# A quantised MLP as a pipeline over six tiles, and the indirect transfers' bound held in a register

**Profile.** One profiled execution on the slowest core, in us unless ns is written; L12 is line 12 of the kernel. 1 busy time (PEld: TensorE's weight loads), 2 busy tenths in 40 slices (PEclk: granted clock), 3 DMA queues, 4 the chain that ended last, 5 costly groups with the idle time before them and its releaser, 6 DMA issues. The chain is left out here.

```text
span 2692.3 us, 32226 instructions
## 1 busy us (share of the span) xinstructions
PE 2187.0 (81%) x10180; PEld 1528.1 (57%) x10180; DVE 1476.1 (55%) x2387; ACT 1047.2 (39%) x2332; POOL 1125.1 (42%) x897
## 2 busy tenths in 40 slices
PE   7896529957899999999774499879997999827996
PEld 5565317735555555555443278645664667625774
DVE  5465404454999999999966445431244256421223
ACT  3213103317888888888722333211221033311210
POOL 1200455532989898898841010040143045232111
PEclk9696659957999999999985669679895889858997
DMA  7003123340111111111100000310121000231112
GB/s 262 11 1 78 42 73 108 88 138 32 48 48 48 48 48 48 48 48 48 48 1 24 0 12 2 82 42 7 46 65 57 1 1 1 50 128 47 35 34 78
DMA packets 73269, 136.45 MB, mean 51 GB/s; under 512 B 12809, under 2 KB 60056, under 8 KB 68181
## 3 DMA queue, kind: packets, MB, share of 16 engines
q1 hardware_dynamic: 59030, 108.90, 13.4%
q0 software_dynamic: 14080, 25.53, 2.8%
HBM read 91.14 MB, written 46.28 MB: 51 GB/s over the span
## 5 line engine op out<-in xcount | busy, mean ns | idle before, releaser
L1748 POOL TENSOR_TENSOR mamba_seen<-mamba_state,mamba_c_all 128x774 f32<-128x774 f32 x256 | 440.8, 1740 | 85.6 <-DVE mamba_state L2045 82.0
L2045 DVE TENSOR_TENSOR_SCAN mamba_state<-mamba_decay,mamba_inject_ps 128x774 f32<-128x774 f32 x256 | 450.0, 1758 | 1.9 <-ACT mamba_decay L1954 1.9
L1828 PE MATMUL mamba_y_ps<-mamba_seen,bimamba_ident 128*128 128x387 f32 x1024 | 376.2, 489 | 1.6 <-POOL mamba_seen L1748 1.5
L1954 ACT ACTIVATE mamba_decay<-mamba_dt,mamba_A 128x256 f32<-128x256 f32 x768 | 329.6, 499 | 10.6 <-DVE mamba_state L2045 9.0
L2031 DVE TENSOR_TENSOR mamba_inject_ps<-mamba_dtu,mamba_b_ps 128x774 f32<-128x774 f32 x256 | 248.0, 969 | 23.0 <-PE mamba_b_ps L1814 13.8
L1828 PEld LDWEIGHTS mamba_y_ps<-mamba_seen,bimamba_ident 128*128 128x128 f32 x1024 | 176.7, 192 | 86.5 <-POOL mamba_seen L1748 3.9
L2699 POOL TENSOR_TENSOR collab_keys<-collab_k_all,collab_mixing 108x1548 f32<-108x1548 f32 (+1 forms) x32 | 89.8, 2826 | 143.3 <-issue 85.1
L1364 DVE COPY geluexp_mlp_turned<-geluexp_mlp_turned_ps 128x768 f32<-128x768 f32 x40 | 38.3, 958 | 174.7 <-PE geluexp_mlp_turned_ps L1288 174.7
L1814 PE MATMUL mamba_b_ps<-mamba_parts,bimamba_sel 128*128 128x258 bf16 x256 | 71.9, 281 | 62.3 <-DVE mamba_inject_ps L2031 58.7
L1246 POOL DMA_INDIRECT geluexp_z<-geluexp_mlp_sent_rows,geluexp_mlp_rows x40 | 38.9, 972 | 189.0 <-DVE geluexp_mlp_sent_rows L1372 183.7
L1279 PE MATMUL geluexp_mlp_hid_ps<-geluexp_up,geluexp_mlp_xt 96*128 x320 | 111.8, 492 | 0.1
(11 more groups left out here) (683 smaller groups left out, 4835.4 us busy)
## 6 DMA issues: line engine op xcount, KB each, us to landing
mamba_c_all<-mamba_c SPq DMA_DIRECT2D x32, 1032.0 KB, 5.5
grouped_xs<-embed_empty SPq DMA_DIRECT2D x1, 7760.0 KB, 27.5
grouped_mlp_rows<-grouped_xs SPq DMA_DIRECT2D x20, 388.0 KB, 3.3
grouped_x_tok<-grouped_z SPq DMA_DIRECT2D x16, 384.0 KB, 6.4
geluexp_up<-in_geluexp_up SPq DMA_DIRECT2D x1, 4608.0 KB, 25.7
geluexp_down<-in_geluexp_down SPq DMA_DIRECT2D x1, 4608.0 KB, 36.2
shared_xs<-embed_empty SPq DMA_DIRECT2D x1, 3880.0 KB, 35.0
geluexp_xs<-embed_empty SPq DMA_DIRECT2D x1, 3880.0 KB, 41.4
```

The lines of the kernel that those rows point to most:

```text
L1748: pool.tensor_tensor(seen[:, s % SEEN_BUFS].rearrange("p (c n) -> p c n", c=IC), state[:, s % STATE_BUFS].rearrange("p (c n) -> p c n", c=IC),
L1828: mm = pe.matmul(y_ps[:, i, 0:PART], ident[:], seen[:, s % SEEN_BUFS, i * PART:(i + 1) * PART], start=False, stop=(n == STATES - 1))
L1954: ins = act.activation(decay[:, buf, c, :, a:b], by_item(dt[:, t % 2])[:, c, :, a:b], ACT.Exp, scale=A[:, back(t), c, n:n + 1])
L2045: dve.tensor_tensor_scan(flat[0], flat[1], flat[2], 0.0, ALU.mult, ALU.add).then_inc(sem["scanned"], 1)
```

**Timings so far.**

| | us |
|---|---|
| median of 3 runs | 2691.65 |
| lowest and highest run | 2690.6, 2694.68 |
| profiled execution, its own time | 2694.29 |
| its span, first to last instruction | 2692.3 |
| stretch of the quantised MLP's block in it | 1446.07 to 1552.84 |

**Task.**

```python
def _quant_act(x, alpha_a):
    a = alpha_a.mean()
    return round_pass(jnp.clip(x / a, QN, QP))
def _quant_w(w, alpha_w):
    return round_pass(jnp.clip(w / alpha_w[:, None], QN, QP))
xq = _quant_act(x0, alpha_a1)
wq1 = _quant_w(w1, alpha_w1)
x1 = jnp.einsum('bsd,hd->bsh', xq, wq1)
x1 = x1 * alpha_w1 * alpha_a1.mean() + b1
x1 = jax.nn.gelu(x1, approximate=False)
x1 = jnp.clip(x1, -10.0, 10.0)
hq = _quant_act(x1, alpha_a2)
wq2 = _quant_w(w2, alpha_w2)
x2 = jnp.einsum('bsh,dh->bsd', hq, wq2)
x2 = x2 * alpha_w2 * alpha_a2.mean() + b2
```

**Modification.** Two things are changed.

First, the bound of the indirect transfers. `held_bound` sets a register once, and the transfers of that stage take it: in `scatter_rows` once per scatter, in `expert_blocks` once ahead of the loop over blocks.

```diff
+def held_bound(pool, name, bound):
+    register = pool.alloc_register(name)
+    pool.reg_mov(register, bound)
+    return pool.snap(register, min_val=0, max_val=bound)
+
-def scatter_rows(pool, x_tok, pos, xs, k, scattered):
-    last_place = xs.shape[0] - 1
+def scatter_rows(pool, name, x_tok, pos, xs, k, scattered):
+    last_place = held_bound(pool, f"last_place_{name}", xs.shape[0] - 1)
...
+                last_row = held_bound(pool, f"last_row_{name}", k * T - 1)
                 for b in range(NB):
...
-                        in_=sent_rows[:, b % RING, :], in_offset=None, bounds_check=k * T - 1,
+                        in_=sent_rows[:, b % RING, :], in_offset=None, bounds_check=last_row,
```

```diff
+    UP = 4
...
             @block.gpsimd
             def _(pool):
-                pool.memset(ones[:], 1.0).then_inc(ones_ready, 1)
+                pool.memset(ones[:], 1.0).then_inc(sem["ones_ready"], 1)
+                pool.wait_ge(sem["step_ready"], 1)
+                for t in range(TILES):
+                    if t >= 2:
+                        pool.wait_ge(sem["up_done"], (t - 1) * K)
+                    pool.tensor_scalar(xs[:, t % 2], xn[:, :, cols(t)], inv_a[0:HALF, 0:1], HIGH, ALU.mult,
+                                       ALU.min).then_inc(sem["xs_step"], 1)
+                    pool.wait_ge(sem["xs_step"], 2 * t + 1)
+                    pool.tensor_scalar(xs[:, t % 2], xs[:, t % 2], LOW, ROUND, ALU.max, ALU.add).then_inc(
+                        sem["xs_step"], 1)
+                    pool.wait_ge(sem["xs_step"], 2 * t + 2)
+                    pool.tensor_scalar(xq[:, t % 2], xs[:, t % 2], ROUND, None, ALU.subtract).then_inc(
+                        sem["xq_ready"], 1)
...
+                def up(t):
+                    pe.wait_ge(sem["xq_ready"], t + 1)
                     for k in range(K):
+                        index = t * K + k
+                        if index >= UP:
+                            pe.wait_ge(sem["g_ready"], index - UP + 1)
...
+                def down(t):
+                    pe.wait_ge(sem["gq_ready"], t + 1)
+                    if t:
+                        pe.wait_ge(sem["y_ready"], 2 * t)
...
+                pe.wait_ge(sem["w1_ready"], 1)
+                up(0)
+                for t in range(TILES):
+                    if t + 1 < TILES:
+                        up(t + 1)
+                    if t == 0:
+                        pe.wait_ge(sem["w2_ready"], 1)
+                    down(t)
...
             def _(act):
-                act.wait_ge(ready, 1)
+                act.wait_ge(sem["scales_ready"], 2)
...
+                gelu(0)
+                for t in range(TILES):
+                    if t + 1 < TILES:
+                        gelu(t + 1)
+                    copy_out(t)
...
             def _(dve):
...
+                dve.wait_ge(sem["mean_done"], 1)
                 link(dve.tensor_scalar(step_a[:, 0:1], mean_ps[:, 0:1], 1.0 / D, None, ALU.mult))
                 link(dve.tensor_scalar(step_a[:, 1:2], mean_ps[:, 1:2], 1.0 / HID, None, ALU.mult))
                 link(dve.reciprocal(inv_a[:], step_a[:]))
-                link(dve.tensor_scalar(xs[:], xn[:], inv_a[0:HALF, 0:1], None, ALU.mult))
-                quantise(xq[:], xs[:])
-                dve.nop().then_inc(ready, 1)
+                dve.nop().then_inc(sem["step_ready"], 1)
+                dve.wait_ge(loaded, 128)
+                dve.tensor_scalar(scale1[:], hid_cols[:, 0], step_a[:, 0:1], None, ALU.mult).then_inc(
+                    sem["scales_ready"], 1)
+                dve.tensor_scalar(scale2[:], out_cols[:, 0], step_a[0:HALF, 1:2], None, ALU.mult).then_inc(
+                    sem["scales_ready"], 1)
+                link(dve.reciprocal(inv_w1[:], step_w1[:]))
+                link(dve.tensor_tensor(w1[:], w1[:], inv_w1[:].unsqueeze(1).broadcast_to([HALF, 2, HID]), ALU.mult))
+                quantise(w1q[:], w1[:])
+                dve.nop().then_inc(sem["w1_ready"], 1)
+                link(dve.reciprocal(inv_w2[:], step_w2[:]))
+                link(dve.tensor_tensor(w2[:], w2[:], inv_w2[:].unsqueeze(1).broadcast_to([128, K, D]), ALU.mult))
+                quantise(w2q[:], w2[:])
+                dve.nop().then_inc(sem["w2_ready"], 1)
...
+                for t in range(TILES):
+                    quantise_hidden(t)
+                    if t:
+                        add_tile(t - 1)
+                add_tile(TILES - 1)
```

More of the change, by code:

```diff
@@ L2189, in quantised_mlp, with cols @@
         mean_ps = st.ps("mean_ps", [128, 2])
-        up_ps = st.ps("up_ps", [128, 2, 512])
+        up_ps = st.ps("up_ps", [128, UP, 512])
         y_ps = st.ps("y_ps", [HALF, 2, 512])
[L2192 to L2202, removed]
+        names = ("ones_ready mean_done chain step_ready w2_ready w1_ready scales_ready xs_step xq_ready up_done "
+                 "g_ready g_step gq_ready down_done y_ready h_ready").split()
+        sem = {n: st.sem(n) for n in names}
+        def cols(t):
+            return slice(t * TILE, (t + 1) * TILE)
         with st.block() as block:
@@ L2210, in _ @@
                 pe.wait_ge(loaded, 128)
-                pe.wait_ge(ones_ready, 1)
+                pe.wait_ge(sem["ones_ready"], 1)
                 for i, steps_in in enumerate((step_a1, step_a2)):
@@ L2216, in _ @@
                                        start=(j == 0), stop=(j == n - 1))
-                mm.then_inc(mean_done, 1)
-                pe.wait_ge(ready, 1)
-                def step(t, first):
+                mm.then_inc(sem["mean_done"], 1)
+                def up(t):
+                    pe.wait_ge(sem["xq_ready"], t + 1)
                     for k in range(K):
-                        if not first or k >= 2:
-                            pe.wait_ge(g_ready, t * K + k - 1)
+                        index = t * K + k
+                        if index >= UP:
+                            pe.wait_ge(sem["g_ready"], index - UP + 1)
@@ L2224, in step @@
                         for j in range(2):
[L2225 to L2230, removed]
+                            mm = pe.matmul(up_ps[:, index % UP, 0:TILE], w1q[:, j, k * 128:(k + 1) * 128],
+                                           xq[:, t % 2, j, :], start=(j == 0), stop=(j == 1))
@@ L2234, in step @@
                                            start=(k == 0), stop=(k == K - 1))
-                    mm.then_inc(down_done, 1)
-                steps(pe, TILES, step)
+                    mm.then_inc(sem["down_done"], 1)
+                pe.wait_ge(sem["w1_ready"], 1)
[6 more added lines that the diff above has]
+                    down(t)
@@ L2239, in _, with gelu @@
             @block.scalar
             def _(act):
-                act.wait_ge(ready, 1)
-                def step(t, first):
-                    if not first:
-                        act.wait_ge(gq_step, 3 * t)
+                act.wait_ge(sem["scales_ready"], 2)
+                def gelu(t):
+                    if t >= 2:
+                        act.wait_ge(sem["gq_ready"], t - 1)
                     for k in range(K):
[L2247 to L2252, removed]
-                    for m in range(2):
-                        act.activation(y[:, m, :], y_ps[:, m, 0:TILE], ACT.Identity, bias=out_cols[:, 1, m:m + 1],
-                                       scale=scale2[:, m:m + 1]).then_inc(y_ready, 1)
@@ L2257, in _, with copy_out @@
-                steps(act, TILES, step)
+                        index = t * K + k
+                        act.wait_ge(sem["up_done"], index + 1)
+                        act.activation(g[:, t % 2, k, :], up_ps[:, index % UP, 0:TILE], ACT.Gelu,
+                                       bias=hid_cols[:, 1, k:k + 1], scale=scale1[:, k:k + 1]).then_inc(
+                                           sem["g_ready"], 1)
+                def copy_out(t):
+                    act.wait_ge(sem["down_done"], t + 1)
+                    if t >= 2:
+                        act.wait_ge(sem["h_ready"], t - 1)
+                    for m in range(2):
+                        act.activation(y[:, t % 2, m, :], y_ps[:, m, 0:TILE], ACT.Identity, bias=out_cols[:, 1, m:m + 1],
+                                       scale=scale2[:, m:m + 1]).then_inc(sem["y_ready"], 1)
@@ L2305, in _ @@
-                steps(dve, TILES, step)
+                dve.nop().then_inc(sem["step_ready"], 1)
[5 more added lines that the diff above has]
+                link(dve.reciprocal(inv_w1[:], step_w1[:]))
```

64 lines of the change are left out of this document (28 added, 36 removed).

**Forecast.** A serial chain, no engine, was taken to bound the quantised MLP. Stage -19.2, register -0.2 and clears +0.3 summed to about -19, from the 2691.65 median to 2672 us; range 2650 to 2686.

**Effect.** Change in run time: -1.1%.

The median went from 2691.61 to 2660.3 us (2657.15 to 2665.35 in 4 runs), a ratio of 0.9885 with a 95% interval of [0.9873, 0.9897]: 31 us faster, where 19 were forecast. The profiled execution took 2658.45 us, with a span of 2656.7.

A forecast was written before the change was run, and what follows sets the result against it.

The forecast's parts named there:

- Direction and bound: Quantised MLP: no engine bounds it but a serial chain of 13.6 us a tile, to be shared by two tiles.
- Set-up: Ahead of the tiles: second weight and input leave DVE's path, so PE starts at 1461.4, 6.1 us earlier.
- Tiles: Pipelined MLP tiles: chain over two tiles 6.8 us, PE 7.3, DVE 6.1; 7.1 us each taken.
- The pass on POOL: Input quantising on POOL: 18 passes of 96 x 688, all taken at 1.95 us; two-operation bounds 1.4 to 3.9.
- The step that failed: MLP tiles: 15 POOL passes hold DVE 26.2 us together; less 6.1 slack, about 20 us lengthen the stage.
- the exclusion: POOL and DVE passes in SBUF: one waits for the other to finish, with about 0.2 us of start-up overlapping.
- The second step that failed: POOL's input tiles: 9.6 us each, done near 1506, before PE wants the last, so POOL's delay costs nothing.
- the sum without collisions: Whole MLP stage with POOL never holding DVE: last add ends at 1513.4, a gain of 39.3 us.
- Register and clears: Indirect transfers' bound in a register: scatters gain nothing, block loop 0.2 us; five more semaphores to clear add 0.3 us.
- The free port: Rival: POOL does not hold DVE's quantising passes; gain 39.3 us, so 2652; chance 0.20.
- The dearer pass: Rival: POOL's two-operation passes cost more, 10 us per extra us; 2682 at 2.9 us; chance 0.27.
- The slower outcome: Rival: POOL's two-operation pass at 4.5 us or more, +6.5 or 2698, and PE fed late; chance 0.04.

The follow-up runs named there:

- the two-input run: Kernel before the change plus 24 idle POOL two-input TENSOR_TENSOR additions beside the tiles' chain; one run, 2688.59 us, stage 113.9.
- the one-input run: Kernel before the change plus 24 idle POOL TENSOR_SCALAR passes (max, add) beside the tiles' chain; one run, 2698.09 us, stage 113.8.
- The run with ACT's scaling: Changed kernel, but ACT multiplies all six input tiles by `inv_a` up front and POOL makes two passes a tile; 2649.74 us, ratio 0.9854.
- the last run: Changed kernel with ACT scaling, three DVE hidden passes, earlier reciprocal and table load, and input passes on DVE, none on POOL; 2634.98 us, ratio 0.9799.

**Why the prediction was right, and where it wasn't.**

*Direction and bound.* Right: the stage was a chain, and sharing it between two tiles gives the gain. With POOL out of the way the pipeline alone takes the stage from 106.0 to 69.2.

*Set-up.* The first `up` was put at 14.6 us behind the memset (1461.4 on the old clock) without collisions, and 12 to 14 us behind the start of the first weight's reciprocal if each of that weight's passes waits for a POOL pass. It came at 15.8, and 9.5 us behind (1451.55 to 1461.06): the three passes, 1.92, 1.48 and 0.96 us, lost 0.7 together, and the second scale vector, 0.72 us beside POOL's first pass where it took 0.23 before, the other 0.5.

*Tiles.* 7.1 us each was near: 6.3 were measured without POOL. It was not PE that paced them there, which was granted 0.76 of its 2.4 GHz against 0.62 in the earlier trace rows, but DVE, whose 6.1 the prediction had set below the chain and PE.

*The pass on POOL.* The one-operation pass was right (1.95 for 1.94). The two with two operations were taken at the same 1.95 and take 2.60 and 2.52 where no quantising pass of DVE lies beside them. The argument that both stages cost the same in either form fell: what is computed sets the price, as 0.76 us for min and max shows.

*The step that failed* is "15 are left, and each can hold DVE for 1.95 - 0.2 = 1.75, together 26.2 us". It carried the exclusion of two-input passes in the earlier trace rows over to POOL's one-input form. DVE's 24 hidden passes took 36.8 us (6 times the means 1310, 1625, 1611 and 1590 ns) where they take 30 alone, so they were held for 7 us in all. By the rule of the Trainium skill (SBUF — State Buffer, Who interferes with whom), whichever comes second blocks for the whole instruction; the two-input run agrees with it (1.24 to 2.25 us), the one-input run doesn't (1.24 to 1.66 inside POOL's 3.3).

The prediction also says that no row shows a POOL pass beside a DVE TENSOR_SCALAR in SBUF. The trace of the kernel before has one, though its POOL instructions are memsets (the line's passes in ns, then the timeline):

```profile
L2012 DVE TENSOR_SCALAR mamba_diag<-bimamba_ident,bimamba_cols_f x12: 269/281/1217, 602.7 to 605.7; 128x128 f32<-128x128 f32 x12
...
603.73 1.28 DVE L2012 TENSOR_SCALAR mamba_diag<-bimamba_ident,bimamba_cols_f 128x128 f32<-128x128 f32 x2
603.98 0.79 POOL L1692 MEMSET mamba_upad<- 128x810 f32 x1
604.68 0.19 POOL L1693 MEMSET mamba_decay<- 128x42 f32 x1
```

A pass of 0.28 us takes 1.22 there and ends at 604.95, 0.1 us behind the last memset. It would have spoken for the exclusion, and it is a third POOL form; the form that the change uses had no row.

*The second step that failed* is "so its own delay costs nothing". POOL was forecast to need 9.6 us a tile and needs 10.2. But the forecast compared that with a PE that DVE's holds had already made late; as DVE is held for less, PE is early, and waits 16.1 us for POOL. An estimate from the forecast's own numbers shows it: POOL done at 1506 is 59.2 us behind the memset, and with the 14.3 us from POOL's end to the last add (78.0 - 63.8) the stage could not be under 73.5, whatever DVE did. The two errors partly cancel: 20.1 us were set down as DVE's, and 11.3 were lost in all against the 66.7 of the sum without collisions (78.0 - 66.7). The run with ACT's scaling, where POOL is through 21 us sooner, comes to the same 66.7; that the two figures are equal is in part chance, as DVE is still held for some passes in it.

*Register and clears.* Right. The scatters keep their 1.28 us. From the last add's end to the next layer norm's first memset it takes 0.32 us more (1.12 to 1.44).

*Rivals.* The free port came nearest in its marks (first `up` 9 us behind the reciprocal), and the first hidden pass of a tile (L2331) ran at 1.22 to 1.28 us in four of the five tiles where POOL was beside it. The other passes beside POOL took 1.66 to 1.75. The dearer pass is true, and cost through POOL's pace, not through DVE. The slower outcome needed a two-operation pass of 4.4 us; single passes reached 4.45 beside DVE, the means 3.4 and 3.1.

*The time.* 2672 was forecast, 2660.3 measured, 11.7 less. 8.8 of it is the stage (86.8 to 78.0), and that this is no more is in part luck, since one step was priced too dear and the other at nothing. The other 2.9 I can't assign: the program outside the stage took between 2573.0 and 2589.9 us in the eleven profiles of this study, before and after alike.

**What to carry to other kernels.**

When work is given to an engine that sat idle, work out its own time per tile under the collisions and hold that against the pace that the others could reach, not against one that they reach while held up. A collision seen for one form of an instruction isn't evidence for another; a run with passes that nobody waits for, beside an unchanged chain, measures it directly. And price a small pass on each engine from rows before giving it away: here DVE did in 0.52 us what took POOL 2.52.

**What was not expected of the hardware.**

- POOL's TENSOR_SCALAR over 96 x 688 in float32 takes 0.76 us for min and max, 1.94 for subtract, 2.52 for max and add or for add and subtract, 2.60 for mult and min, all of them without a quantising pass of DVE beside them. The Trainium skill (GPSIMD Engine Reference, Engine selection) calls one-input passes roughly line rate; of these only the 0.76 comes near the 0.51 that DVE takes for min and max in the last run. Two-input addition, at 1.33, is cheaper on POOL than one-input subtraction (into bf16) at 1.94.
- A one-input POOL pass and a DVE quantising pass do not take turns for their whole length: DVE loses nothing to 0.5 us, POOL nothing (2.51 at 1482.45 in the changed kernel) to 1.9, up to 4.45 for a pass of 2.51. The single rows of the one-input run fit a POOL pass that needs its turn only in its first and last 0.6 us. Why that is so stays open; no run here looked inside a pass.
